# A vision tower of 16 images: a new order of attention's small steps and of the expert stage's edges

### Which function is being tuned?

```
h   = patches @ W^T + b + pos                    # 16 images, 1024 tokens, 64 dims
a   = layernorm(h)
q,k,v = a @ Wq + bq, a @ Wk + bk, a @ Wv + bv    # 8 heads of 8 dims
s   = q k^T / sqrt(8) + col_bias                 # col_bias from 16384 edges
h   = h + softmax(s) v @ Wo + bo
x   = layernorm(h)
p   = softmax(x @ router^T); top 2 of 8, renormalised -> combine
h   = h + x + sum_e combine[e] * (gelu(x @ w1[e] + b1[e]) @ w2[e] + b2[e])
```

### What was edited?

In attention, the slots of the small steps are permuted: the output projection comes ahead of the second half of Q and K, the transposition and the router follow, and the squares come after the router. VectorE's steps are moved along: the second half of splitting Q and K gets a slot of its own, and the ranking and weighing of the experts come one and three slots earlier. In the expert stage, ScalarE runs a GELU over 128 x 1 elements ahead of its waits, so that its table is loaded there; the first hidden rows go ahead of the last values; the first GELU waits for two quads fewer; VectorE transposes the last attention output after the first gate, and image 15's finishing is cut into single steps over units 2 to 33. The last image's sums, moves, transpositions and stores are done in two halves of its columns.

```diff
-AUX_SLOTS = {0: ("qk0", 0), 2: ("qk0", 1), 4: ("qk1", 0), 6: ("qk1", 1), 8: ("out_proj", 0), 10: ("out_proj", 1),
-             12: ("sq", 0), 14: ("post_t", 0), 16: ("router", 0), 18: ("router", 1), 20: ("embed", 0),
-             22: ("embed", 1), 24: ("v", 0), 26: ("v", 1), 28: ("combine_t", 0), 30: ("norm_t", 0)}
+AUX_SLOTS = {0: ("qk0", 0), 2: ("qk0", 1), 4: ("out_proj", 0), 6: ("out_proj", 1), 8: ("qk1", 0), 10: ("qk1", 1),
+             12: ("post_t", 0), 14: ("router", 0), 16: ("router", 1), 18: ("sq", 0), 19: ("embed", 0), 22: ("embed", 1),
+             24: ("v", 0), 26: ("v", 1), 28: ("combine_t", 0), 30: ("norm_t", 0)}
...
-CENTRE_SLOT, SCALE_SLOT, SHIFT_SLOT, LEAD_SLOT, NORM_SLOT = 10, 12, 14, 23, 26
-ROUTER_EXP_BLOCK = 40
+CENTRE_SLOT, SCALE_SLOT, SPLIT_SLOT, SHIFT_SLOT, LEAD_SLOT, NORM_SLOT = 6, 10, 13, 20, 23, 28
+ROUTER_EXP_BLOCK = 36
...
-POST_UNITS = {2: "out_proj", 8: "post_t", 12: "router", 20: "combine_t"}
-CENTRE_UNIT, SCALE_UNIT = 4, 5
-ROUTER_UNIT = 15
-RANK_UNIT, ORDER_UNIT, WEIGH_UNIT = 16, 17, 18
-COMBINE_SLOT, WEIGH_SLOT = 20, 25
+POST_UNITS = {2: "out_proj", 12: "post_t", 16: "router", 32: "combine_t"}
+STATS_UNITS = {4: range(NCH // 2), 5: range(NCH // 2, NCH)}
+SPREAD_UNIT, CENTRE_UNIT, SCALE_UNIT, ADD_UNIT = 6, 7, 8, 9
+ROUTER_UNIT = 21
+SHARE_UNIT, ABOVE_UNIT, EQUAL_UNIT, TIE_UNIT, ADD_TIES_UNIT, RANK_UNIT = 23, 24, 25, 26, 27, 28
+CHOOSE_UNIT, WEIGH_UNIT, PARTS_UNIT = 29, 30, 31
+COMBINE_SLOT, WEIGH_SLOT = 19, 22
...
                     split_high(bp, link)
-                    if bp:
-                        split_low(link)
...
             @block.scalar
...
+                def move_half(n):
+                    act.wait_ge(half_summed, n + 1)
+                    if n == 0:
+                        act.wait_ge(y_ready, NB - Y_BUFS)
+                    cols = slice(n * BANK // 2, (n + 1) * BANK // 2)
+                    nc.scalar.activation(yT[:, (NB - 1) % Y_BUFS, cols], last_ysum[n][:, cols],
+                                         ACT.Copy).then_inc(yT_moved, 1)
+
                 all_batches(act, body)
+                nc.scalar.activation(first_gelu[:, :], neg_half[:, 0:1], ACT.Gelu)
                 act.wait_ge(experts_loaded, 16 * EXPERT_LOADS)
-                act.wait_ge(pv_done, QUADS * NB)
+                act.wait_ge(pv_done, QUADS * NB - H_BUFS // 2)
...
-                move(NB - 1)
+                move_half(0)
+                move_half(1)
...
             @block.vector
...
                         if slot == SCALE_SLOT and b:
-                            scale_tokens(b - 1, st)
+                            scale_tokens(b - 1)
+                            add_tokens(b - 1)
+                        if slot == SPLIT_SLOT and b + 1 < NB:
+                            split_low(st["link"])
...
+                            if step == "out_proj":
+                                measure_tokens(range(NCH), st)
...
                         if slot == CENTRE_SLOT and b:
-                            centre_tokens(b - 1, st)
+                            spread_tokens(st)
+                            centre_tokens(st)
...
                 all_batches(v, body)
-                evacuate(NB - 1, 3)
+                evacuate(NB - 1, 3, turn=False)
                 st = {}
                 v.wait_ge(pv_done, QUADS * NB)
                 for u in range(UNITS):
                     gate(u)
+                    if u == 0:
+                        turn_out()
...
+                for n in range(2):
+                    take_half(n)
...
             @block.tensor
...
+                def sum_last(n, us):
+                    b = NB - 1
+                    cols = slice(n * BANK // 2, (n + 1) * BANK // 2)
+                    for u in us:
+                        m = u % PAIRS
+                        pe.wait_ge(gated_ready, u + 1)
+                        if m == 0 and n == 0:
+                            pe.wait_ge(yT_moved, b)
+                        if m == 0:
+                            for t in range(2):
+                                pe.matmul(last_ysum[n][D * t:D * (t + 1), cols], b2_rows[:, t, :],
+                                          m_cT[:, b % 2, cols], start=True, stop=False)
+                        for t in range(2):
+                            rest = slice(t * BANK + cols.start, t * BANK + cols.stop)
+                            last = pe.matmul(last_ysum[n][D * t:D * (t + 1), cols], w2[:, m, :],
+                                             gated[:, u % H_BUFS, rest], start=False, stop=(m == PAIRS - 1))
+                    if us[-1] == UNITS - 1:
+                        last.then_inc(half_summed, 1)
...
-                for q in range(QUADS - LAG, QUADS):
-                    values(NB - 1, q)
                 pe.wait_ge(experts_loaded, 16 * EXPERT_LOADS)
+                values(NB - 1, QUADS - 2)
+                hidden_rows(0)
+                values(NB - 1, QUADS - 1)
                 pe.wait_ge(spread_ready, 2 * PARTS + 1)
                 pe.wait_ge(b2_placed, 16 * 2 * PARTS)
                 pe.wait_ge(exped, BLOCKS * NB)
-                hidden_rows(0)
                 hidden_rows(1)
-                for u in range(0, UNITS, 2):
+                for u in range(0, UNITS - 2, 2):
                     weight_rows(u)
-                    if u + 2 < UNITS:
-                        hidden_rows(u + 2)
-                        hidden_rows(u + 3)
-                    weight_rows(u + 1)
+                    hidden_rows(u + 2)
+                    if u == 0:
+                        weight_rows(u + 1)
+                    hidden_rows(u + 3)
+                    if u:
+                        weight_rows(u + 1)
...
-                sum_experts(UNITS - 2)
-                sum_experts(UNITS - 1)
-                for b in range(NB):
-                    if token_unit(b) >= UNITS:
-                        by_token(b)
+                u = UNITS - 2
+                weight_rows(u)
+                by_token(NB - 2)
+                sum_last(0, (u - 2, u - 1))
+                weight_rows(u + 1)
+                pe.wait_ge(gelued, UNITS - 1)
+                sum_last(1, (u - 2, u - 1))
+                sum_last(0, (u, u + 1))
+                sum_last(1, (u, u + 1))
+                turn_half(0)
+                turn_half(1)
```

More of the change, by code:

```diff
@@ L543, in vector_steps @@
             lead = (lead_step, lead_centre, normalise)
-            first = (spread_of, lead_subtract, split_low)
+            first = (spread_of, lead_subtract, split_low, subtract_mean)
             shift = (shift_of, flag_of)
@@ L548, in vector_post, with measure_tokens, spread_tokens, centre_tokens @@
         def vector_post(v):
-            chain, measure, centre, _, _, _, _ = vector_steps(v)
+            chain, _, _, _, _, _, (spread_of, _, _, subtract_mean) = vector_steps(v)
             def h1_rows(c):
                 return h1[:, :, :] if c is None else h1[:, c, :]
[L555 to L559, removed]
+            def measure_tokens(chunks, st):
+                for c in chunks:
+                    last = v.bn_stats(p_stats[:, c, :], h1_rows(c))
+                if NCH - 1 in chunks:
+                    st["plink"](last)
+                    alone(v)
+            def spread_tokens(st):
+                spread_of(p_stats, p_mv, p_ve, st["plink"], p_var_ready)
+            def centre_tokens(st):
+                subtract_mean(h1_rows, p_mv, p_centred, st["plink"])
+            def scale_tokens(bq):
                 x2_rows = x2[:, :, :, :].rearrange("p c t d -> p t c d")
@@ L563, in scale_tokens, with add_tokens @@
                 v.tensor_tensor(x2_rows, by_half(p_centred[:, :, :]), scales, ALU.mult).then_inc(x2_made, 1)
+            def add_tokens(bq):
+                x2_rows = x2[:, :, :, :].rearrange("p c t d -> p t c d")
                 v.wait_ge(x2_made, bq + 1)
-                v.tensor_tensor(by_half(hq), by_half(h1[:, :, :]), x2_rows, ALU.add)
+                v.tensor_tensor(by_half(H_all[:, ds(bq * NCH, NCH), :]), by_half(h1[:, :, :]), x2_rows, ALU.add)
             def post_step(step, bq, filled, st):
@@ L576, in post_step @@
                     v.wait_ge(aux_drained, filled)
-                    measure(h1_rows, p_stats, link)
                 elif step == "post_t":
@@ L591, in post_step, with share_experts @@
                     v.tensor_copy(cT[:, :], aux.bitcast(BF16)[:, 0:BANK]).then_inc(aux_drained, 1)
-            def rank_experts(bq, st):
-                link, close = st["plink"], st["pclose"]
+            own = rprob[:, :, :].unsqueeze(3).broadcast_to([P, NCH, NX, NX])
+            other = rprob[:, :, :].unsqueeze(2).broadcast_to([P, NCH, NX, NX])
+            def share_experts(bq, st):
+                link = st["plink"]
                 v.wait_ge(router_exped, bq + 1)
@@ L600, in rank_experts, with compare_above, compare_equal, break_ties @@
                                      r_inv[:, :].unsqueeze(2).broadcast_to([P, NCH, NX]), ALU.mult))
```

(144 more changed lines are left out.)

### What did one profiled run look like?

One profiled execution on the slowest core, in us unless ns is written; L12 is line 12 of the kernel. 1 busy time (PEld: TensorE's weight loads), 2 busy tenths in 40 slices (PEclk: granted clock), 3 DMA queues, 4 the chain that ended last, 5 costly groups with the idle time before them and its releaser, 6 DMA issues. The chain is left out here.

```text
span 1172.4 us, 21673 instructions
## 1 busy us (share of the span) xinstructions
PE 1093.3 (93%) x7913; PEld 318.5 (27%) x7914; DVE 612.0 (52%) x1700; ACT 1029.6 (88%) x1127; POOL 126.6 (11%) x137
## 2 busy tenths in 40 slices
PE   3599999999999999999999999999999999899998
PEld 2122222222222222222222222222222222233332
DVE  8433555554545454555545454545454424467665
ACT  1399999999999999999999999999999999754553
POOL 3204010101001010101111110101010000000000
PEclk7699999999999999999999999999999999999999
DMA  2531313131222122323231322223131320022321
GB/s 53 123 84 41 92 42 92 43 89 43 82 46 73 49 76 51 83 51 83 52 83 47 87 48 61 74 56 78 40 86 33 92 61 10 14 61 71 84 73 50
DMA packets 62128, 75.06 MB, mean 64 GB/s; under 512 B 26220, under 2 KB 30572, under 8 KB 61996
## 3 DMA queue, kind: packets, MB, share of 16 engines
q1 hardware_dynamic: 59740, 73.03, 24.1%
q10 hardware_dynamic: 1776, 0.24, 0.1%
q0 software_dynamic: 480, 0.06, 0.1%
HBM read 36.70 MB, written 35.65 MB: 62 GB/s over the span
## 5 line engine op out<-in xcount | busy, mean ns | idle before, releaser
L1246 ACT ACTIVATE probs<-psum 128x1024 f32<-128x1024 f32 x1024 | 944.3, 1138 | 42.5 <-PE psum L1448 42.5
L1464 PE MATMUL psum<-probs,VA 128*32 128x512 f32 x4096 | 545.7, 605 | 1.1 <-ACT probs L1246 0.5
L1448 PE MATMUL psum<-QA,KA 54*128 54x512 bf16 x2048 | 326.2, 384 | 10.2 <-issue 3.1
L1448 PEld LDWEIGHTS psum<-QA,KA 54*128 54x128 bf16 x2048 | 74.4, 93 | 471.9 <-ACT probs L1246 436.9
L1314 DVE STREAM_TRANSPOSE oT<-psum 128x512 f32<-128x512 f32 x64 | 45.9, 717 | 218.6 <-PE psum L1464 218.6
L1464 PEld LDWEIGHTS psum<-probs,VA 128*32 128x32 f32 x4096 | 82.5, 108 | 147.5 <-issue 114.8
L1281 ACT ACTIVATE probs<-psum,b 128x1024 f32<-128x1024 f32 x64 | 67.8, 1110 | 53.4 <-PE psum L1517 53.4
L1395 DVE TENSOR_TENSOR probs<-probs,psum 128x1024 f32<-128x1024 f32 x64 | 78.2, 1221 | 51.3 <-PE psum L1527 31.1
L481 DVE TENSOR_SCALAR qk<-psum,b_qk,scale_qk 128x512 f32<-128x512 f32 x32 | 25.3, 793 | 85.3 <-PE psum L662 85.3
L1185 POOL TENSOR_TENSOR p_rstd<-p_ve,neg_half 128x8 f32<-128x8 f32 x16 | 32.3, 2021 | 310.5 <-DVE p_ve L427 310.5
L1517 PE MATMUL psum<-m_x,w 64*128 64x512 f32 x256 | 60.5, 591 | 1.5 <-ACT probs L1281 1.5
(11 more groups left out here) (171 smaller groups left out, 778.6 us busy)
## 6 DMA issues: line engine op xcount, KB each, us to landing
QA<-q_parts_d SPq DMA_DIRECT2D x64, 192.0 KB
KA<-k_parts_d SPq DMA_DIRECT2D x64, 192.0 KB
q_parts_d<-qk_parts SPq DMA_DIRECT2D x32, 192.0 KB, 2.4
k_parts_d<-qk_parts SPq DMA_DIRECT2D x32, 192.0 KB, 2.7
xT<-in_xT SPq DMA_DIRECT2D x16, 256.0 KB, 2.6
q_parts_d<-qk_parts SPq DMA_DIRECT2D x32, 128.0 KB, 2.6
k_parts_d<-qk_parts SPq DMA_DIRECT2D x32, 128.0 KB, 2.5
x_d<-x2T SPq DMA_DIRECT2D x16, 256.0 KB, 2.1
```

The costliest lines, as they stand in the source:

```text
L1246: nc.scalar.activation(probs[:, k % PROB_BUFS, :], score_buf(buf_of(k)), ACT.Exp).then_inc(exped, 1)
L1448: last = pe.matmul(score_buf(buf_of(k))[:, (g % 2) * BANK:(g % 2 + 1) * BANK], KA[rows_of(h, SCORE_ROWS), h // 2, jt * P:(jt + 1) * P], QA ...
L1464: last = pe.matmul(o_acc[32 * g:32 * g + 32, :], VA[:, jt, h, :], probs[:, k % PROB_BUFS, (g % 2) * BANK:(g % 2 + 1) * BANK], start=(jt == ...
```

### How long did it take before?

| what | us |
|---|---|
| median of 3 runs | 1176.4 (1175.14 to 1176.45) |
| the profiled execution's own time | 1174.37 |
| its span in the trace | 1172.4 |
| ScalarE busy | 1029.6 (88%) |
| TensorE matmuls busy | 1093.3 (93%) |
| VectorE busy | 612.0 (52%) |
| GpSimd busy | 126.6 (11%) |

### What did the forecast say?

The prediction took ScalarE to bound attention and TensorE the expert stage. Its terms, 16 + 2.5 + 2.5 + 1 = 22 us, led from 1176.4 to 1154.4 us, with a range of 1149 to 1162.

### What happened to the run time?

Faster: a run takes 2.4% less time than it did.

The changed kernel takes 1147.34 us (median of 4 runs, 1146.74 to 1148.77) against 1175.77 us before: 28.4 us less, ratio 0.976 (95% interval 0.974 to 0.978). The profiled execution took 1148.77 us with a span of 1145.4 us.

A forecast was written before the change was run, and what follows sets the result against it.

The forecast's parts named there:

- attention's term: Attention, where ScalarE's exponentials bound: 16 us gained of the 17.5 us that ScalarE idles in 27 waits on scores.
- The first wait: Attention, each image, 0.55 us: transposition of slot 14 waits for VectorE's drain of squares behind layer norm's steps; should go.
- The second wait's cause: Attention, each image, 0.73 us after slot 28: said to come from late combine weights; ranking and weighing earlier should remove it.
- The crowded slots may give a little back: Attention, slots 18 to 25: the steps added there may cost a little of the gain; no separate size given.
- how the prediction thought the change might lose: Attention: VectorE's run of steps delays evacuations, three waits in 14 images, about 1190 us; slower by over 0.2%: chance 0.04.
- The expert stage: After attention, TensorE's stage: 2.5 us from its start, 2.5 us from fewer gate waits, 1 us from the tail.
- the start: Expert stage's start: loading ScalarE's table at once brings first GELU about 2 us forward, earlier second weight rows some tenths: 2.5 us.
- image 15's finishing steps: Expert stage: about half of TensorE's 6.2 us of gate waits lies beside them; cutting them into single steps frees 2.5 us.
- The tail: Kernel's end: first half's sums fill a 1.38 us wait, moves and transpositions overlap, two more DMAs cost some: 1 us.

### Why the prediction had the direction and most causes, but too small a gain

The main cause of the 28.4 us is the end of two waits per image in attention, where ScalarE's exponentials set the pace. With attention's new order alone the kernel took 1155.2 us, 20.3 us less than before; with the new expert stage alone 1167.9 us, 7.6 us less. The image pitch fell from 60.32 to 58.80 us.

- **The size of attention's term is the step that failed.** The prediction took the 17.5 us of idle time that the profile listed for 27 waits of ScalarE, and counted 16 of them. Attention gave 20.3: of the 6.4 us by which the gain was forecast too small, 4.3 are here. A wait costs more than its listed idle time. The first of an image, listed as 0.55 us, cost 0.66: the pitch fell from 60.32 to 59.66 us when it alone was taken away. The second, listed as 0.73, cost 0.86, the rest of the 1.52 us by which the pitch fell in all. 14 x 0.66 + 13 x 0.86 = 20.4 us. The reason is that the records of back-to-back exponentials overlap, and a wait undoes that: without a wait they are 0.92 us apart although one right after a wait lasts 1.02 us, and across the two waits their ends lie 1.57 and 1.75 us apart. The Trainium skill says that an instruction's write acknowledgement overlaps with the next instruction ("Perfetto Trace Analysis", Optimizing Scalar/DVE Operations), and that back-to-back activations overlap by about 93 ns ("ScalarE: Activation LUTs", What ACT_TABLE_LOAD costs). This trace agrees right after a wait, with 0.10 us; further on in a run the records grow, to 1.25 us just ahead of the first wait, and overlap by more.
- **The first wait was read rightly.** The prediction said that a small step of TensorE, the transposition ahead of the router, waited until VectorE had read the squares out of the PSUM bank that all small steps share (their drain), and that this drain stood behind the layer norm's steps. So it did: it stood behind the scaling, and that behind GpSimd's power of 2.0 us. With the scaling one slot later and nothing else, the kernel took 1165.9 us, 9.6 us less.
- **The second wait's cause was misread.** The prediction said that the combine weights were late. They were ready at 521.63 us and their transposition began at 522.89, released by the drain of V in the same bank; with only the normalising moved behind that drain the kernel took 1167.7 us, 7.8 us less. The weighing had a share, but by its place ahead of that drain on VectorE: TensorE still waited 0.44 us there, and with the weighing three slots earlier as well this wait was gone. That the sum did not suffer is luck: the change moved the normalising too, which the prediction did not name.
- **"The crowded slots may give a little back": they did not.** After the change VectorE is done 0.42 us before it has to read out attention's accumulator at slot 25. That this is close was shown by the run with the scaling and the normalising moved and the weighing three slots earlier, in the old order of small steps: that reading came late, values and exponentials waited, and the time rose from 1158.1 to 1164.3 us. This is how the prediction thought the change might lose, by a late reading of the accumulator that holds up values and scores. In the new order it does not set in. There the ranking no longer waits for the router's exponential (3.6 us before, 3.8 us in that run); that this makes the room is not shown by a run of its own.
- **The expert stage was under-counted by 1.6 us**: 6 us forecast, 7.6 measured. By the two traces the start gave 2.2 us (2.5 forecast; the first GELU came 2.2 us earlier after the last exponential, and the second weight rows gave nothing more). From the weight rows of the fifth unit to those of the 63rd, 3.95 us went (2.5 forecast): TensorE waited 3.4 us for gates there before, at units 6, 7 and 18 to 20, around image 15's finishing steps as the prediction said, and not at all after. The tail gave 1.4 us (1 forecast). These three were read from traces and not run one by one.

Two numbers, the slots of the scaling and of the normalising, give 17.4 us of attention's 20.3 in the old order of small steps (1158.1 us), with 0.25 us per image left behind TensorE's 0.44 us wait for the drain of V. Weighing earlier, the obvious next number, takes that away but loses more there; the last 2.9 us came only with the whole new order. Which of its moves is needed for them was not tried.

### What carries over to other kernels?

Where one engine sets the pace, price a recurring wait by the distance between the ends of the two operations around it less the usual distance, not by the idle time that a profile shows. The distance between starts can mislead: it gave 0.88 us for a wait that cost 0.66. The best check is the pitch of one repetition. Before permuting steps, look for the drain of a shared buffer that stands behind something it does not need in an engine's program order: here one number for each of the two waits gave most of the gain. Room on an engine off the critical path counts only ahead of its next deadline: weighing three slots earlier is part of the faster new order here and costs 6 us in the old one.

### What did the hardware show?

A delay need not be listed as idle time. With the scaling and the normalising moved, and nothing else, ScalarE has not one idle row in an image, yet its group of 64 exponentials lasts 59.32 us against 59.07, and its pitch is 59.05 us against 58.80. The 0.25 us lie at one place: two neighbours end 1.16 us apart there instead of 0.92, with only 0.14 us between the end of the one record and the start of the next. The rest is overlap that neighbours otherwise have.

The table load for GELU began 0.01 us after the last exponential's end (991.28), and the small GELU that asks for it 1.29 us after the load began. The Trainium skill has 1283 ns for the load and about 1380 ns of draining for a switch ("ScalarE: Activation LUTs", What ACT_TABLE_LOAD costs); the load agrees with the 1.28 us of this trace, and no draining shows between the last exponential and the GELU.

At the start of attention the granted TensorE clock falls to its lower level of 1.2 GHz (0.50 in the views below) at 47 to 48 us, around the end of an idle time of TensorE of 3.05 us before and 3.79 us after. It is back at 2.4 GHz at about 55 us before and 57 us after. The first view is before, the second after (start:end, length, TensorE busy, granted clock, DMA share, GB/s). After, ScalarE waits once more in this stretch, 0.66 us. With only the scaling moved, so with the start unchanged, the first exponential is at 48.70 us and this wait lasts 0.79 us: it differs between executions and is not the change's.

```profile
48.00:50.00 2.00, 1.60 (x6) 0.52 0.13 35
...
54.00:56.00 2.00, 2.00 (x15) 0.77 1.06 165
56.00:58.00 2.00, 2.00 (x18) 1.00 1.16 164
```

```profile
48.00:50.00 2.00, 2.00 (x10) 0.50 0.08 22
...
54.00:56.00 2.00, 2.00 (x12) 0.50 1.07 171
56.00:58.00 2.00, 2.00 (x16) 0.68 0.04 9
```
